# Batch tokens of the first attention layer loaded and normed at earlier places of the keys' stage, and row maxima turned one output tile sooner

**Profile.** The page is one execution under the profiler, slowest core; times in us unless marked ns, Lnnn a source line. Parts: engine busy times, 40 slices in busy tenths (PEclk is TensorE's granted clock), DMA queues, the critical chain, the costliest instruction groups (busy, mean ns, idle before and its releaser), DMA issues.

```text
span 1460.3 us, 28335 instructions
## 1 busy us (share of the span) xinstructions
PE 1305.2 (89%) x10624; PEld 936.2 (64%) x10624; DVE 896.3 (61%) x1572; ACT 571.7 (39%) x1029; POOL 476.2 (33%) x380
## 2 busy tenths in 40 slices
PE   6976799999999879886989999999996799999997
PEld 5854567767776667621436666765764577777776
DVE  5875366656666546554546656656664577777762
ACT  3422444344434445443452432343242433333331
POOL 3582435432541100000342311331230744444450
PEclk9997899999999999999999999999998899999999
DMA  8945241454233546899893542562412301111100
GB/s 323 316 143 165 93 144 70 117 164 157 73 98 121 188 149 208 321 379 370 320 345 120 177 155 74 170 199 82 126 41 87 116 30 60 61 60 61 60 34 37
DMA packets 128854, 219.56 MB, mean 150 GB/s; under 512 B 27287, under 2 KB 48279, under 8 KB 124687
## 3 DMA queue, kind: packets, MB, share of 16 engines
q1 hardware_dynamic: 128782, 218.58, 44.1%
HBM read 135.67 MB, written 82.88 MB: 150 GB/s over the span
## 4 chain that ended last, share of the span: by engine, by line
PE 45%; issue 21%; DVE 8%; POOL 6%; ACT 6%; DMA 5%; SPq 2%; POOLq 0%; DVEq 0%; ACTq 0%
PE b L152 7%; PE b L154 7%; PE b L153 7%; PE b L1485 3%; PE b L1935 3%; DVE f_mix L2150 2%; PE b L1658 2%; PE b L1659 2%; PE b L1660 2%; ACT a_pr L1097 2%; PE b L1968 2%; PE b L1579 2%; PE b L1457 2%; PE b L1588 2%; ACT e_gt L1854 2%
## 5 line engine op out<-in xcount | busy, mean ns | idle before, releaser
L1097 ACT ACTIVATE a_pr<-b 120x512 f32<-120x512 f32 x256 | 133.8, 602 | 104.6 <-PE b L1485 104.6
L1261 DVE TENSOR_REDUCE a_mx<-b 128x4 f32<-128x480 f32 x256 | 151.6, 652 | 4.6 <-PE b L1457 4.5
L1033 POOL TENSOR_TENSOR a_atl<-a_pvs,a_ath 128x512 fp32r<-128x512 f32 x64 | 81.2, 1293 | 213.7 <-ACT a_ath L1141 213.7
L992 POOL TENSOR_TENSOR a_rstd<-a_ve,a_mhalf 128x4 f32<-128x4 f32 x16 | 16.2, 1012 | 322.3 <-DVE a_ve L1210 322.3
L1658 PE MATMUL b<-a_woh,a_ath 128*128 128x512 f32 x256 | 105.9, 414 | 3.8 <-POOL a_atl L1033 3.8
L152 PE MATMUL b<-a_xth,a_wqh 128*128 128x512 f32 x256 | 103.4, 404 | 0.0
L1659 PE MATMUL b<-a_wol,a_ath 128*128 128x512 f32 x256 | 102.4, 400 | 0.0
L1660 PE MATMUL b<-a_woh,a_atl 128*128 128x512 f32 x256 | 102.0, 399 | 0.0
L153 PE MATMUL b<-a_xtl,a_wqh 128*128 128x512 f32 x256 | 101.3, 396 | 0.0
L154 PE MATMUL b<-a_xth,a_wql 128*128 128x512 f32 x256 | 101.2, 395 | 0.0
L1383 DVE SCALAR_TENSOR_TENSOR a_x<-b,a_gate,a_x 128x512 f32 (+1 forms) x64 | 47.8, 747 | 85.8 <-PE b L1660 85.8
(11 more groups left out here) (219 smaller groups left out, 3255.7 us busy)
## 6 DMA issues: line engine op xcount, KB each, us to landing
a_rp<-s_rp SPq DMA_DIRECT2D x128, 256.0 KB, 4.4
s_x<-a_x SPq DMA_DIRECT2D x16, 1024.0 KB, 4.2
s_rp<-e_chosen SPq DMA_DIRECT2D x16, 1024.0 KB, 7.7
s_rp<-e_xc SPq DMA_DIRECT2D x16, 1024.0 KB, 8.1
kv_xb<-in_x SPq DMA_DIRECT2D x8, 1024.0 KB, 10.9
a_xr<-in_x_t SPq DMA_DIRECT2D x8, 1024.0 KB, 6.1
a_x<-in_x SPq DMA_DIRECT2D x8, 1024.0 KB, 8.1
s_xn<-a_xn SPq DMA_DIRECT2D x8, 1024.0 KB, 4.6
```

The source lines that it names most:

```text
L1033: pool.tensor_tensor(atl[:, g], pvs[:, g], f(ath[:, g]), ALU.subtract).then_inc(a_lo, 1)
L1097: act.activation(pr[:, h % RING, :], bank[k][0:S2, :], ACT.Exp, scale=SCALE)\
L1261: dve.tensor_reduce(mx[:, t, :, r], bank[k][:, 0:HJ * S2].rearrange("p (a s) -> p a s", a=HJ), AX.X, ALU.max).then_inc(free[k], 1)
```

**Timings so far.**

| | us |
|---|---|
| device time, median of 3 runs | 1460.74 (1458.74 to 1462.37) |
| the profiled execution's own time | 1462.05 |
| its span | 1460.3 |
| PE busy | 1305.2 (89%) |
| DVE busy | 896.3 (61%) |
| ACT busy | 571.7 (39%) |
| POOL busy | 476.2 (33%) |

**Reference program.**

```python
def _layernorm(x, axis=-1, eps=1e-05): ...
def _L0_xattn_ref(Q, K, V, W_q, W_k, W_v, W_o):      # 16 heads of 32
    q, k, v = split(Q @ W_q.T), split(K @ W_k.T), split(V @ W_v.T)
    probs = softmax(q @ k^T / sqrt(32))
    return merge(probs @ v) @ W_o.T
# _L0_ffn_ref: 32 experts x 4 sets route tokens by a maximum over groups of 32 tokens
# _L1_xattn_ref: as above with biases and a key mask; _L1_ffn_ref: mixes of each token with the token before it
x = x + tanh(g_xattn[0]) * _L0_xattn_ref(_layernorm(x), ctx, ctx, ...)
x = x + tanh(g_ffn[0]) * _L0_ffn_ref(_layernorm(x), ...)
x = x + tanh(g_xattn[1]) * _L1_xattn_ref(_layernorm(x), ctx, ctx, mask, ...)
x = x + tanh(g_ffn[1]) * _L1_ffn_ref(_layernorm(x), ...)
```

**Change tried.** In the keys' stage, batch 0's turned tokens and norms are loaded at unit 9 (before: 18, with keys and values, which stay at 18), and batch 1's at unit 22 (before: after the stage). GpSimd's norm of batch 0 goes from units 21 and 23 to 12 and 14, its high and low parts from 25 to 28 to 18 to 21, the rounding of the query weights from 20 and 21 to 17 and 19, the load of those weights from 13 to 12. The x tiles have two buffers in place of three. In the head of the first attention, ScalarE no longer takes the high parts of batch 1's tokens and of the output weight before the first `negated_max`; they stand in the first turn, after `values(0)` and after `values(1)`. TensorE's wait for the output weight's low part moves from the head to the output product of the first turn. In every turn of both attentions but the last, `max_rows` stands in the third output tile after its step 1 (before: fourth tile, step 0) and the next batch's `scores` of group 0 after its step 3 (before: fourth tile, step 1).

```diff
--- before.py
+++ after.py
@@ -75,7 +75,7 @@
 Engines = namedtuple("Engines", "sync gpsimd scalar vector tensor")
 LN_STEPS = 4
 MERGE_AT, NORM_AT, QUERIES_AT, MAXIMA_AT, ROWS_AT = 39, 40, (42, 44, 47, 51), (45, 49, 53, 55), 57
-Ahead = namedtuple("Ahead", "load_weights load_first load_output_weight constants first_norm query_weights_high first_norm_high "
+Ahead = namedtuple("Ahead", "load_weights load_first load_keys load_second load_output_weight constants first_norm query_weights_high first_norm_high "
                             "first_norm_low")
 
 Begun = namedtuple("Begun", "load_ahead gather evict_act evict_dve on_act chosen")
@@ -167,7 +167,7 @@
 
     N = B * S2
     HALF = N // 2
-    NB, NK, NV, NX = 4, 3, 4, 3
+    NB, NK, NV, NX = 4, 3, 4, 2
     w_hl = [(sb(f"kv_wh{i}", [P, C, D], F32R), sb(f"kv_wl{i}", [P, C, D], F32R)) for i in range(3)]
     wh, wl = [a for a, _ in w_hl], [a for _, a in w_hl]
     ch, cl = sb("kv_ch", [P, C, N], F32R), sb("kv_cl", [P, C, N], F32R)
@@ -191,7 +191,7 @@
     k_st, v_st = [sem(f"kv_k_st{i}") for i in range(NK)], [sem(f"kv_v_st{i}") for i in range(NV)]
     mask_in, held_done, vm_done = sem("kv_mask_in"), sem("kv_held_done"), sem("kv_vm_done")
     k_raw, kept_done, k_new, bvm_done = sem("kv_k_raw"), sem("kv_kept_done"), sem("kv_k_new"), sem("kv_bvm_done")
-    x_in, norm_st = [sem(f"kv_x_in{i}") for i in range(NX)], [sem(f"kv_norm_st{i}") for i in range(2)]
+    x_in, norm_st = [sem(f"kv_x_in{i}") for i in range(NX)], [sem(f"kv_norm_st{i}") for i in range(3)]
     const, ve_done, rstd_done = (sem("kv_" + s) for s in ("const", "ve_done", "rstd_done"))
     chain, pchain = sem("kv_chain"), sem("kv_pchain")
 
@@ -203,7 +203,7 @@
     SLOT = (0, 1, 2, 0)
     SPLITS = {3: 1, 9: 2, 14: 3}
     MASKS, LAST_K = 12, len(units) - 4
-    NORMED, NORMED_HIGH, NORMED_LOW = {21: (0, 1), 23: (2, 3)}, {25: (0, 1), 27: (2, 3)}, {26: (0, 1), 28: (2, 3)}
+    NORMED, NORMED_HIGH, NORMED_LOW = {12: (0, 1), 14: (2, 3)}, {18: (0, 1), 20: (2, 3)}, {19: (0, 1), 21: (2, 3)}
 
     def norm_after(n):
 
@@ -231,7 +231,7 @@
 
         def store_norm(j):
             sp.wait_ge(rstd_done, j + 1)
-            sp.dma_start(norms_d[j], norms[:, j]).then_inc(norm_st[j > 0], 16)
+            sp.dma_start(norms_d[j], norms[:, j]).then_inc(norm_st[min(j, 2)], 16)
 
         def store_k(lay, u):
             n, m, half = 8 * lay + u, u // 2, u % 2
@@ -256,7 +256,6 @@
         sp.dma_start(bv[:, :], biases[1].partition_broadcast(S2)).then_inc(bias_in, 16)
         sp.dma_start(mask_i[:, :], mask.rearrange("b s -> (b s)").partition_broadcast(P)).then_inc(mask_in, 16)
         sp.dma_start(mcol_i[:, :], mask_t).then_inc(mask_in, 16)
-        load_x(2)
         for n, (lay, kind, u) in enumerate(units):
             if n == 8:
                 for b in range(NB):
@@ -271,19 +270,23 @@
             j = stored_after(n)
             if j is not None:
                 store_norm(j)
-            elif n % 3 == 2 and NX <= n // 3 + 2 < B:
-                j = n // 3 + 2
+            elif n % 3 == 2 and n // 3 + NX < B:
+                j = n // 3 + NX
                 sp.wait_ge(ve_done, j - NX + 1)
                 load_x(j)
-            if n == 13:
+            if n == 9:
+                sp.wait_ge(norm_st[0], 16)
+                following.load_first(sp)
+            if n == 12:
                 following.load_weights(sp)
             if n == 18:
                 for b in range(NK):
                     sp.wait_ge(k_st[b], 32 * len(range(b, 8, NK)))
                 sp.wait_ge(v_st[0], 16)
-                sp.wait_ge(norm_st[0], 16)
-                sp.wait_ge(ve_done, B - 2)
-                following.load_first(sp)
+                following.load_keys(sp)
+            if n == 22:
+                sp.wait_ge(norm_st[1], 16)
+                following.load_second(sp)
             if n == LAST_K + 1:
                 sp.wait_ge(full[LAST_K % NB], LAST_K // NB + 1)
                 following.load_output_weight(sp)
@@ -291,7 +294,7 @@
             sp.wait_ge(k_st[i], 32 * len(range(i, 16, NK)))
         for i in range(NV):
             sp.wait_ge(v_st[i], 16 * 16 // NV)
-        sp.wait_ge(norm_st[1], 16 * (B - 1))
+        sp.wait_ge(norm_st[2], 16 * (B - 2))
 
     def gpsimd(pool):
         steps = Steps(pool, pchain)
@@ -341,7 +344,7 @@
         for n, (lay, kind, u) in enumerate(units):
             if n in SPLITS:
                 high_parts(SPLITS[n])
-            if n == 20:
+            if n == 17:
                 following.query_weights_high(act)
             if kind == "k" and not lay:
                 act.wait_ge(full[n % NB], n // NB + 1)
@@ -710,10 +713,16 @@
         sp.dma_start(tie[:, :], io["tie"].partition_broadcast(P)).then_inc(c_in, 16)
 
     def load_first(sp):
-        sp.wait_ge(const, 4)
+        sp.wait_ge(const, 3)
         load_turned(sp, 0)
+
+    def load_first_keys(sp):
         load_keys(sp, 0)
         load_v(sp, 0)
+
+    def load_second(sp):
+        sp.wait_ge(xt_lo, C)
+        load_turned(sp, 1)
 
     def constants(pool, n):
 
@@ -753,7 +762,7 @@
                                               compare_op=ALU.not_equal, fill=1.0, base=-d,
                                               pattern=[[-2, C], [-8, C], [1, DK]], channel_multiplier=0))
             pool.drain().then_inc(const, 1)
-        if route and n == 21:
+        if route and n == 19:
             for c in range(C):
                 pool.wait_ge(w_hi[0], c + 1)
                 pool.tensor_tensor(wql[:, c], raw_q[:, c], f(wqh[:, c]), ALU.subtract).then_inc(w_lo[0], 1)
@@ -885,8 +894,6 @@
     def sync(sp):
         if route:
             load_x(sp, 0)
-            sp.wait_ge(xt_lo, C)
-            load_turned(sp, 1)
         else:
             for q in range(4):
                 front.written(sp, q)
@@ -1082,8 +1089,6 @@
             act.wait_ge(c_in, 16 * 4)
             act.activation(gate[:, :], gate[:, :], ACT.Tanh).then_inc(gated, 1)
             queries(None, range(C))
-            output_weights_high(act)
-            first_norm_high(act, 1)
             negated_max(None)
 
         def turn(i):
@@ -1108,9 +1113,13 @@
             values(0)
             if merge and last:
                 after[0].transposed(act, None, (0, 1))
+            if route and first_turn(i):
+                first_norm_high(act, 1)
             for h in range(8, 12):
                 exp(h)
             values(1)
+            if route and first_turn(i):
+                output_weights_high(act)
             if tail:
                 second_norm(i, (0, 1))
             if merge and last:
@@ -1547,7 +1556,6 @@
                     queries(None, r + 2)
             max_rows(None)
             scores(None, 0, 0)
-            pe.wait_ge(w_lo[1], C)
 
         def logits(i):
             pe.wait_ge(free["t"], TB.n(i, "logits", 0))
@@ -1644,7 +1652,7 @@
                 queries(i, 3)
                 for t in range(NT):
                     max_tile(i, i + 1, 1, t)
-            if merge and first_turn(i):
+            if first_turn(i):
                 pe.wait_ge(w_lo[1], C)
             if merge and last_:
                 after[0].banks_back(pe)
@@ -1663,9 +1671,9 @@
                     if not last_:
                         if t < 2:
                             max_tile(i, i + 1, 2 + t, m)
-                        if t == NT - 1 and m == 0:
+                        if t == NT - 2 and m == 1:
                             max_rows(i)
-                        if t == NT - 1 and m == 1:
+                        if t == NT - 2 and m == 3:
                             scores(i, i + 1, 0)
 
         turns(pe, turn)
@@ -1697,7 +1705,7 @@
         return Engines(sync, gpsimd, scalar, vector, tensor), banks_free, ident, mhalf, \
             Behind(load_behind, lambda act, k: scalar(act, k), lambda dve, k: vector(dve, k),
                    lambda pe, k: tensor(pe, None, k))
-    ahead = Ahead(load_weights, load_first, load_output_weight, constants, first_norm, query_weights_high,
+    ahead = Ahead(load_weights, load_first, load_first_keys, load_second, load_output_weight, constants, first_norm, query_weights_high,
                   first_norm_high, first_norm_low)
     return Engines(sync, gpsimd, scalar, vector, tensor), ahead
```

**Forecast.** TensorE was taken to bound the kernel, but to stand still for others in the first 155 us. Gains of 9 (keys' stage), 12 (head) and 5 us (turns) sum to 26 us: 1435 us, range 1424 to 1447 us.

**Outcome.** The kernel needs nearly the same time, 0.48% less.

| | before | after |
|---|---|---|
| median, us | 1460.74 (1458.74 to 1464.0, 5 runs) | 1454.74 (1451.99 to 1455.15, 5 runs) |
| ratio after / before | | 0.9952, 95% interval 0.9935 to 0.9968 |
| span of the profiled execution, us | 1460.3 | 1453.4 |

The account below looks back on a forecast made before the run.

Parts of the forecast that it names:

- the stage's term: Keys' stage: spreading GpSimd's work over idle time removes most of TensorE's 9.6 us of waits; estimated gain 9 us.
- The head's term: Head of first attention: of TensorE's 18.2 us of waits about 15.8 go, about 4 come back; net gain 12 us.
- The turns' term: Seven turns of the first attention: earlier scores remove the 0.66 us wait and small gaps; gain about 5 us.
- strongest other way: Keys' stage: early loads and GpSimd slowing VectorE stall TensorE at 50 to 80 us, about 1468 us; chance slower 0.02.

**Why the forecast named the right direction and a gain four times too large.**

The forecast was 1435 us, faster by 26 us: 9 us from the keys' stage, 12 us from the head of the first attention, 5 us from the turns. Measured: 1454.74 against 1460.74 us, ratio 0.9952 (0.9935 to 0.9968), 6.0 us. The direction was right because two of the three terms held; the third had the wrong sign.

**Main cause.** The keys' stage did not give 9 us, it ended 11.0 us later (VectorE's last eviction of values, `kv_vo`, at 127.76 against 116.75 us), and that took back nearly all that the head had won. Most of it is batch 1's norm on GpSimd, which ran beside VectorE's last units. With one wait added that holds this norm until the stage's last value is evicted, and nothing else altered, the last `kv_vo` came 9.2 us sooner, at 118.52 us, and the kernel took 1446.87 us, ratio 0.9872 (0.9851 to 0.9893), a span 7.8 us shorter than with the change as it is.

**How the norm slows VectorE.** While GpSimd worked on `a_xr` (batch 1's tokens), VectorE's `kv_fill` and `kv_kept`, two steps of making the second layer's keys, which read two tiles of SBUF (the on-chip memory that both engines work in), took 2.10 and 1.98 us instead of 0.66 us. The reduction beside them, which reads one, stayed at 0.64 us, and the eviction `kv_vo`, which reads a bank of TensorE's results and one SBUF tile, at 0.74 us. GpSimd paid too: its four subtractions took 7.85 us there and 5.94 us in the kernel before, where VectorE was idle beside them. With the norm held back, the same two operations of the last unit took 0.66 us each again. The Trainium skill ("SBUF — State Buffer", section "Who interferes with whom") states that a VectorE instruction with two SBUF inputs contends with a GpSimd instruction that reads SBUF, and that one with at most one SBUF input, outside the 2-port performance modes, does not. By that rule the trace agrees: 2.10 against 0.66 us for the first kind, 0.64 against 0.65 us for the second. These operations lie in a chain, masking, mean, fill, sum, high part, low part, that every pair of units goes through, so a pair took 7.7 us instead of 4.64 us, and TensorE's first estimate of row maxima waited 4.9 us for the first queries' copy by ScalarE, which stood behind that chain in ScalarE's list.

**The step that failed: the stage's term.** It took GpSimd's work to be spread over idle time and TensorE's 9.6 us of waits for `kv_vo` to go, a gain of 9 us; the new stage cost about 11 us instead. Two things were missed. First, batch 1's norm was counted as taken out of the head's way, and its new place, beside VectorE's chain at the stage's end, had no price in the sum. Second, batch 0's norm was only moved to stand ahead of other maskings. GpSimd works its list in order: the norm waited 4.64 us for its tokens' statistics to land and ran until 69.92 us, so the first new key was masked then instead of at 59.71 us; and the query weights' low parts, moved from unit 21 to 19, started later, at 85.67 instead of 77.04 us, since they stand behind a power that waited 9.77 us for VectorE's statistics. The waits for `kv_vo` became 14.1 us. Even with batch 1's norm out of the stage they were 11.5 us, not 0; with batch 0's norm nearly left out they were still 8.5 us. (Single traces of an unchanged stage gave 9.6, 6.2 and 9.2 us.)

So the early place gained nothing, and it cost TensorE about 3 us of the stage. Its first query matmul, which follows its last work of the stage, stood at 116.80 and 116.98 us in two runs with batch 0's work early and batch 1's norm out of the stage, at 111.81 to 113.97 us in four with batch 0's work in its old place, the last of them with the early loads, and at 113.16 us with batch 0's norm nearly left out. With hardly any norm of batch 0 left in the stage, TensorE left it no sooner than before, so getting that norm out of the way was not enough to win the 9 us. What the 9.6 us of waits hang on stays open: the low parts of the weights, and VectorE's own list, were not tried alone.

In total time, with head and turns of the change but the old stage the kernel took 1446.99 us, with batch 0's part early and batch 1's after the stage 1450.72 us. The intervals of those two overlap (ratios 0.9871, 0.9850 to 0.9892, and 0.9898, 0.9878 to 0.9919).

**The head's term held.** TensorE's 14.4 us for `a_mt` and 3.8 us for `a_wol` went. Head and turns of the change over the old stage took 1446.99 us, the turns alone 1457.84 us on the same chip: 10.9 us by the medians, 12.6 us by the ratios, where 12 were forecast. What was moved into the first turn did cost: in the kernel after, TensorE waits in that turn 2.24, 1.84 and 1.93 us for exponentials (before: 1.3 and 0.4 us), in the second and third case behind ScalarE's eight extra high parts (2.18 + 2.22 us).

**The turns' term held.** The earlier `max_rows` and scores alone gave a ratio of 0.9957 (0.9936 to 0.9978), 6.3 us of 1460.74 (5.9 us by the medians) where 5 were forecast. In the traces each turn from one `a_mt` to the next became 0.7 us shorter, from 47.85 to 47.15 us. Between 180 us and the end of the first attention's turns TensorE's waits of scores for exponentials fell from 6.0 us in 12 to 2.1 us in 6. The second attention gained next to nothing, as forecast: the kernel after was 7.0 us ahead of the kernel before in its trace when that attention first loaded x (633.3 against 640.3 us), and 6.7 us ahead when the part behind it did (1101.9 against 1108.6 us).

**The sum as it came out.** By the medians, head and turns over the old stage gain 16.8 us (1463.76 to 1446.99 us), and the whole change gains 6.0 us, so the new stage costs 10.8 us, or 11.8 us by the ratios. The traces agree without being part of that sum. ScalarE's `a_mt`, the row maxima that the first scores need, came with the old stage at 134.10 us, with batch 1's norm held back at 137.20 us and in the kernel after at 146.16 us, so 3.1 us go with batch 0's work and 9.0 us with batch 1's norm. Held back, that norm is still early enough to spare the first turn its wait: from the first `a_mt` to the second it took 47.9 us, and 50.2 us with the old stage. That fits the equal times of the kernel with the one wait added (1446.87 us) and the one with the old stage (1446.99 us).

The forecast's strongest other way did name VectorE slowed by GpSimd, but at 50 to 80 us, and gave a slower kernel a chance of 0.02. It came at 112 to 127 us, where the chain through VectorE set TensorE's pace. The early loads that it feared did not hold the stage up: with them and the two x buffers, but batch 0's work in its old place, TensorE's first query matmul stood at 113.97 us, against 113.33 us before.

**What to carry to other kernels.**

Work moved to an idle engine has two prices beside its own time: what stands behind it in that engine's list, and which operations of the other engines it runs beside. Lay the moved work's window over the timeline of the engine that feeds the critical one, and look for operations there that have been slow beside the same kind of work already. If work has slack at both ends, as batch 1's norm had (done at 132 us, needed at 147 us), start it when the critical chain is past, not as soon as its data are there. And mark a stage's end by the engine that bounds the kernel: here VectorE's last eviction stood at 118.33 us with batch 0's work early and at 117.99 us without, while TensorE's first query matmul stood at 116.80 and 113.56 us.

**What the hardware showed that was not expected.**

- GpSimd's tensor-tensor work made VectorE's two-input SBUF operations three times as long (0.66 to 2.10 us), while reductions and evictions beside them kept their time. The kernel before shows it too: `kv_fill` had a longest time of 1.72 us beside 0.66 us as its median, and `kv_kept` took 1.98 us at 94.22 us, beside batch 0's norm.
- A late engine was made later by its own list: GpSimd's low parts moved two units ahead in the program and began 8.6 us later on the chip.
